# Convolution and rounding in groups of four chunks: ScalarE evicts, GpSimd scales

### What is the reference?

```python
def act_quant(x):
    scale = 127.0 / jnp.clip(jnp.max(jnp.abs(x), axis=-1, keepdims=True), 1e-05)
    return jnp.clip(jnp.round(x * scale), -128, 127) / scale
...
def _L0_ffn_ref(x, w1, conv_w, conv_b, w2):
    ...
    h = bit_linear(x, w1)                  # 1024 -> 4096
    h = depthwise_conv1d(h.transpose(0, 2, 1), conv_w, conv_b)
    h = h.transpose(0, 2, 1)
    h = jax.nn.silu(h)
    return bit_linear(h, w2)               # act_quant(h), 4096 -> 1024

x = x + 0.5 * _L0_ffn_ref(_layernorm(x, axis=-1), ...)
x = x + _L0_attn_ref(_layernorm(x, axis=-1), ...)
x = x + 0.5 * _L0_ffn_ref(_layernorm(x, axis=-1), ...)
```

### What does the change do?

The convolution takes four chunks at a time (`conv_group`). ScalarE does the first tap with the bias out of PSUM, into `ar2`; VectorE does the other two taps over all four chunks, with a drain once per pass of four; ScalarE then does the four Silus. The first product goes through seven PSUM banks instead of two; the banks of a group come free when its edge copies and its Silus are done. In the rounding (`round_hidden_grouped`) GpSimd does the multiplication by the row scale, and VectorE the four other passes, each over four chunks with one drain; `kq4` is a new buffer of four chunks for the integers.

```diff
+    def conv_group(cg, banks, vts, isfirst, w, extra_wait):
+        scr = lambda cl, a, b: ar2[:, cl * 512 + a: cl * 512 + b]
+        for cl in range(4):
...
+                vs1 = k.rec("sc", lambda e, cl=cl, hb=hb, cw2=cw2, cbc=cbc:
+                            e.activation(scr(cl, 0, 512), hb[:, 0:512],
+                                         AF.Identity, bias=cbc, scale=cw2),
+                            wait=wt, inc="sc", drain=(cl == 0))
+        for cl in range(4):
...
+            wt = [("sc", vs1)] if cl == 0 else None
...
+                k.rec("ve", lambda e, cl=cl, hb=hb, cw1=cw1:
+                      e.scalar_tensor_tensor(
+                    scr(cl, 1, 512), hb[:, 0:511], cw1, scr(cl, 1, 512),
+                    ALU.mult, ALU.add), wait=wt, drain=(cl == 0))
...
+        for cl in range(4):
...
+                k.rec("ve", lambda e, cl=cl, hb=hb, cw0=cw0, gv=gv:
+                      e.scalar_tensor_tensor(
+                    gv(2, 512), hb[:, 0:510], cw0, scr(cl, 2, 512),
+                    ALU.mult, ALU.add), drain=(cl == 0))
...
+        k.bar("ve")
+        for cl in range(4):
...
+            vcar = k.rec("ve", lambda e, c=c, hb=hb: e.tensor_copy(
+                hedge[:, c * 2:c * 2 + 2], hb[:, 510:512]), inc="ve")
...
+        for cl in range(4):
...
+            vsil = k.rec("sc", lambda e, c=c, ncol=ncol: e.activation(
+                g[:, c * 512:c * 512 + ncol], g[:, c * 512:c * 512 + ncol],
+                AF.Silu), wait=[("ve", vcar)] if cl == 0 else None,
+                inc="sc", drain=(cl == 0))
...
+    def round_hidden_grouped(w, v_rows, ar2_wait=0):
+        for gi in range(8):
+            h0 = gi * 4
+            for cl in range(4):
+                hc = h0 + cl
+                vpool = k.rec("gp", lambda e, hc=hc, w=w: e.tensor_tensor(
+                    g[:, hc * 512:hc * 512 + w],
+                    g[:, hc * 512:hc * 512 + w], bca[:, 0:w], ALU.mult),
+                    wait=([("ve", v_rows), ("sc", k.v("sc"))]
+                          if (gi == 0 and cl == 0) else None),
+                    inc="gp", drain=(cl == 0))
+            for cl in range(4):
+                hc = h0 + cl
+                k.rec("ve", lambda e, hc=hc, cl=cl, w=w: e.tensor_scalar(
+                    kq4[:, cl * 512:cl * 512 + w],
+                    g[:, hc * 512:hc * 512 + w], 1.0, 512.0, ALU.mult,
+                    ALU.add), wait=[("gp", vpool)] if cl == 0 else None,
+                    drain=(cl == 0))
...
+                HB = [psA, psB, psE, psF, psC, psG, psD]
...
+                    banks = [HB[(cg * 4 + cl) % 7] for cl in range(4)]
...
-                        conv_chunk(c, hb, vt, kind == 0, w)
-                        pb_free[id(hb)] = k.v("ve")
+                        vts.append(vt)
+                    xw = [("gd", v_rpfree), ("ve", k.v("ve"))] \
+                        if cg == 0 else []
+                    conv_group(cg, banks, vts, kind == 0, w, xw)
+                    for cl in range(4):
+                        pb_free[id(banks[cl])] = {"ve": k.v("ve"),
+                                                  "sc": k.v("sc")}
...
-            for hc in range(HCH):
-                vR = round_chunk(
-                    Rh[:, hc * 512:hc * 512 + w],
-                    g[:, hc * 512:hc * 512 + w], w, 0, 0,
-                    [("ve", vbc)] if hc == 0 else None, True, False)
+            vR = round_hidden_grouped(w, vbc, ar2_wait=v_rpfree)
```

More of the change, by code:

```diff
@@ L175, in build @@
     kqs = A("kqs", [128, 512], I32, 20 * KB_)
+    kq4 = A("kq4", [128, 2048], I32, 118 * KB_)
     wfull = A("wfull", [128, 32768], F32, 30 * KB_)
@@ L465, in ln_quant @@
         return vlast
+    def conv_group(cg, banks, vts, isfirst, w, extra_wait):
+        scr = lambda cl, a, b: ar2[:, cl * 512 + a: cl * 512 + b]
+        vs1 = None
+        for cl in range(4):
+            c = cg * 4 + cl
+            hb = banks[cl]
+            cw2 = cw[:, c * 3 + 2:c * 3 + 3]
+            cbc = cb[:, c:c + 1]
+            wt = [("te", vts[cl])]
+            if cl == 0:
+                wt += extra_wait
+            if isfirst:
+                vs1 = k.rec("sc", lambda e, cl=cl, hb=hb, cw2=cw2, cbc=cbc:
+                            e.activation(scr(cl, 0, 511), hb[:, 1:512],
+                                         AF.Identity, bias=cbc, scale=cw2),
+                            wait=wt, inc="sc", drain=(cl == 0))
+            else:
+                vs1 = k.rec("sc", lambda e, cl=cl, hb=hb, cw2=cw2, cbc=cbc:
+                            e.activation(scr(cl, 0, 512), hb[:, 0:512],
+                                         AF.Identity, bias=cbc, scale=cw2),
+                            wait=wt, inc="sc", drain=(cl == 0))
+        for cl in range(4):
+            c = cg * 4 + cl
+            hb = banks[cl]
+            cw1 = cw[:, c * 3 + 1:c * 3 + 2]
+            he1 = hedge[:, c * 2 + 1:c * 2 + 2]
+            wt = [("sc", vs1)] if cl == 0 else None
+            if isfirst:
+                k.rec("ve", lambda e, cl=cl, hb=hb, cw1=cw1:
+                      e.scalar_tensor_tensor(
+                    scr(cl, 0, 511), hb[:, 0:511], cw1, scr(cl, 0, 511),
+                    ALU.mult, ALU.add), wait=wt, drain=(cl == 0))
+            else:
+                k.rec("ve", lambda e, cl=cl, hb=hb, cw1=cw1:
+                      e.scalar_tensor_tensor(
+                    scr(cl, 1, 512), hb[:, 0:511], cw1, scr(cl, 1, 512),
+                    ALU.mult, ALU.add), wait=wt, drain=(cl == 0))
+                k.rec("ve", lambda e, cl=cl, cw1=cw1, he1=he1:
+                      e.scalar_tensor_tensor(
+                    scr(cl, 0, 1), he1, cw1, scr(cl, 0, 1),
+                    ALU.mult, ALU.add))
+        for cl in range(4):
+            c = cg * 4 + cl
+            hb = banks[cl]
+            cw0 = cw[:, c * 3 + 0:c * 3 + 1]
+            he0 = hedge[:, c * 2:c * 2 + 1]
+            he1 = hedge[:, c * 2 + 1:c * 2 + 2]
+            gv = lambda a, b, c=c: g[:, c * 512 + a:c * 512 + b]
+            if isfirst:
+                k.rec("ve", lambda e, cl=cl, hb=hb, cw0=cw0, gv=gv:
+                      e.scalar_tensor_tensor(
+                    gv(1, 511), hb[:, 0:510], cw0, scr(cl, 1, 511),
+                    ALU.mult, ALU.add), drain=(cl == 0))
+                k.rec("ve", lambda e, cl=cl, gv=gv: e.tensor_copy(
+                    gv(0, 1), scr(cl, 0, 1)))
+            else:
+                k.rec("ve", lambda e, cl=cl, hb=hb, cw0=cw0, gv=gv:
+                      e.scalar_tensor_tensor(
+                    gv(2, 512), hb[:, 0:510], cw0, scr(cl, 2, 512),
+                    ALU.mult, ALU.add), drain=(cl == 0))
+                k.rec("ve", lambda e, cl=cl, cw0=cw0, he0=he0, gv=gv:
+                      e.scalar_tensor_tensor(
+                    gv(0, 1), he0, cw0, scr(cl, 0, 1), ALU.mult, ALU.add))
+                k.rec("ve", lambda e, cl=cl, cw0=cw0, he1=he1, gv=gv:
+                      e.scalar_tensor_tensor(
+                    gv(1, 2), he1, cw0, scr(cl, 1, 2), ALU.mult, ALU.add))
+        k.bar("ve")
+        vcar = None
+        for cl in range(4):
+            c = cg * 4 + cl
+            hb = banks[cl]
+            vcar = k.rec("ve", lambda e, c=c, hb=hb: e.tensor_copy(
+                hedge[:, c * 2:c * 2 + 2], hb[:, 510:512]), inc="ve")
+        vsil = None
+        ncol = 511 if isfirst else 512
+        for cl in range(4):
+            c = cg * 4 + cl
+            vsil = k.rec("sc", lambda e, c=c, ncol=ncol: e.activation(
+                g[:, c * 512:c * 512 + ncol], g[:, c * 512:c * 512 + ncol],
+                AF.Silu), wait=[("ve", vcar)] if cl == 0 else None,
+                inc="sc", drain=(cl == 0))
+        return vcar, vsil
@@ new lines, in round_hidden_grouped @@
+    def round_hidden_grouped(w, v_rows, ar2_wait=0):
+        vR = None
+        vpool = None
+        for gi in range(8):
[16 more added lines that the diff above has]
+            for cl in range(4):
+                hc = h0 + cl
+                wcc = None
+                if cl == 0:
+                    wcc = [("gd", ar2_wait)] if (gi == 0 and ar2_wait) \
+                        else []
+                k.rec("ve", lambda e, hc=hc, cl=cl, w=w:
+                      e.scalar_tensor_tensor(
+                    ar2[:, cl * 512:cl * 512 + w],
+                    kq4[:, cl * 512:cl * 512 + w], 512.0,
+                    g[:, hc * 512:hc * 512 + w], ALU.subtract,
+                    ALU.subtract), wait=wcc, drain=(cl == 0))
+            for cl in range(4):
+                k.rec("ve", lambda e, cl=cl, w=w: e.tensor_single_scalar(
+                    ar2[:, cl * 512:cl * 512 + w],
+                    ar2[:, cl * 512:cl * 512 + w], -0.5, ALU.is_le),
+                    drain=(cl == 0))
+            for cl in range(4):
+                hc = h0 + cl
+                vR = k.rec("ve", lambda e, hc=hc, cl=cl, w=w:
+                           e.scalar_tensor_tensor(
+                    Rh[:, hc * 512:hc * 512 + w],
```

(39 more changed lines are left out.)

### Where does the old version spend its time?

One profiled execution on the slowest core, in us unless ns is written; L12 is line 12 of the kernel. 1 busy time (PEld: TensorE's weight loads), 2 busy tenths in 40 slices (PEclk: granted clock), 3 DMA queues, 4 the chain that ended last, 5 costly groups with the idle time before them and its releaser, 6 DMA issues.

```text
span 11156.1 us, 67461 instructions; the slowest of 8 cores (11083.6 to 11156.1 us)
## 1 busy us (share of the span) xinstructions
PE 3939.6 (35%) x16166; PEld 1561.8 (14%) x16166; DVE 6067.2 (54%) x11192; ACT 878.3 (8%) x1470; POOL 80.7 (1%) x99
## 2 busy tenths in 40 slices
PE   0023243423324342344444444333224433333242
PEld 0001011111101111122122212100011111111011
DVE  6675857666585765232232222345476557557765
ACT  0010000101000010101100111010000000000000
POOL 0000000000000000000000000000000000000000
PEclk9986666766667676656656666555577766766676
DMA  2211121212112121200000000111112221321122
GB/s 84 87 57 49 30 57 42 61 42 68 49 31 61 42 57 42 57 4 4 4 4 4 0 4 4 49 38 38 44 43 76 76 57 34 102 61 42 57 79 61
DMA packets 886176, 501.73 MB, mean 45 GB/s; under 512 B 695682, under 2 KB 835394, under 8 KB 882722
## 3 DMA queue, kind: packets, MB, share of 16 engines
q1 hardware_dynamic: 831666, 403.03, 13.5%
q0 software_dynamic: 54128, 94.38, 3.3%
HBM read 423.98 MB, written 83.89 MB: 46 GB/s over the span
## 4 chain that ended last, share of the span: by engine, by line
DVE 50%; PE 24%; issue 8%; DMA 8%; DVEq 4%; ACT 3%; ACTq 1%; another core or an unknown queue 1%; POOLq 0%; SPq 0%
DVE bca L392 4%; PE psA L661 4%; DVEq L72 4%; DVE bca L539 4%; DVE Rh L405 3%; DVE g L385 3%; PE psB L661 3%; PE psA L831 3%; DVE bca L490 3%; DVE kqs L389 3%; DVE bca L395 3%; PE psD L375 3%; DVE bca L493 3%; DVE g L499 3%; PE psB L831 3%
## 5 line engine op out<-in xcount | busy, mean ns | idle before, releaser
L320 PE MATMUL psC<-rows,onesr 1*128 1x512 f32 (+2 forms) x72 | 67.5, 1035 | 1894.5 <-DVE Rh L405 1878.8
L617 PE MATMUL psA<-rp,wba 128*128 128x512 bf16 x1024 | 294.4, 439 | 711.2 <-DVE rp L402 271.2
L661 PE MATMUL psA<-Rh,wba 128*128 128x512 bf16 (+2 forms) x2560 | 511.9, 357 | 88.2 <-DMA wba<-wq2s 87.4
L661 PE MATMUL psB<-Rh,wbb 128*128 128x512 bf16 (+2 forms) x2560 | 474.5, 339 | 75.3 <-DMA wbb<-wq2s 74.6
L831 PE MATMUL psA<-y,wqh 128*128 128x512 bf16 x1024 | 315.2, 464 | 519.4 <-ACT cosf L792 355.4
L539 DVE TENSOR_REDUCE bca<-g 128x512 f32<-128x16384 f32 (+2 forms) x20 | 440.8, 22040 | 22.3 <-ACTq L74 22.3
L511 ACT ACTIVATE g<-g 128x512 f32<-128x512 f32 (+1 forms) x512 | 322.2, 629 | 1536.8 <-DVE hedge L509 1536.6
L385 DVE TENSOR_TENSOR g<-g,bca 128x512 f32<-128x512 f32 (+2 forms) x640 | 374.6, 585 | 61.7 <-issue 2.2
L405 DVE SCALAR_TENSOR_TENSOR Rh<-kqs,bca 128x512 bf16<-128x512 int32 (+2 forms) x640 | 375.3, 586 | 50.0 <-issue 2.1
L392 DVE SCALAR_TENSOR_TENSOR bca<-kqs,g 128x512 f32<-128x512 int32 (+2 forms) x640 | 374.6, 585 | 48.8 <-issue 0.8
L866 DVE COPY vtm<-psT 128x512 bf16<-128x512 bf16 x64 | 27.2, 425 | 686.0 <-PE psT L861 686.0
(11 more groups left out here) (232 smaller groups left out, 7347.3 us busy)
## 6 DMA issues: line engine op xcount, KB each, us to landing
wba<-wq2s SPq DMA_DIRECT2D x80, 1024.0 KB
wbb<-wq2s SPq DMA_DIRECT2D x80, 1024.0 KB
wba<-wq1s SPq DMA_DIRECT2D x64, 1024.0 KB
wbb<-wq1s SPq DMA_DIRECT2D x64, 1024.0 KB
xs<-ar POOLq DMA_DIRECT2D x14, 2048.0 KB, 13.8
wfull<-w1T SPq DMA_DIRECT2D x1, 16384.0 KB
wfull<-w2T SPq DMA_DIRECT2D x1, 16384.0 KB
x4a<-xs SPq DMA_DIRECT2D x8, 2048.0 KB
```

The lines of the kernel that those rows point to most:

```text
L617: wb=wb: e.matmul(hb[:, 0:TT], wb[:, ic * 512 + cl * 128: ic * 512 + cl * 128 + 128], rp[:, ic * 512:(ic + 1) * 512], start=(ic == 0), sto ...
L661: e.matmul(ob_[:, 0:w], wb[:, hc * 128:(hc + 1) * 128], Rh[:, hc * 512:hc * 512 + w], start=(hc == 0), stop=(hc == HCH - 1)),
```

### How long did it take before?

| | before |
|---|---|
| time, median of 3 (range) | 11135.67 us (11128.82 to 11147.9) |
| profiled execution: time, and span of its slowest core | 11157.61 us, 11156.1 us |
| VectorE (DVE) busy | 6067.2 us, 54% |
| TensorE (PE) busy | 3939.6 us, 35% |
| ScalarE (ACT) busy | 878.3 us, 8% |
| GpSimd (POOL) busy | 80.7 us, 1%, nearly all of it issuing transfers |
| chain that ended last | DVE 50%, PE 24%, issue 8%, DMA 8%, DVEq 4%, ACT 3% |
| rounding passes L385, L392, L405 (all windows, x640 each) | 374.6, 374.6, 375.3 us |
| rounding passes L389 and L395, one of 128x512 | 0.427 us each |
| one-column copies L508, L509 | 0.16 us each |
| a ScalarE bias eviction of 128x512 out of PSUM (L1059) | 0.687 us |

### What happened to the run time?

Faster: a run takes 2.3% less time than it did.

The changed kernel takes 10881.5 us (median of 8 runs, 10876.4 to 10890.3) against 11136.6 us: ratio 0.9771, interval 0.9760 to 0.9782, so 255 us less (11136.6 x 0.0229).

A forecast was written before the change was run, and what follows sets the result against it. VectorE was taken to run without a pause in the convolution and rounding of sixteen full windows while TensorE waits. 11136 less 230 (rounding) and 75 (convolution) gave about 10830 us, range 10430 to 11200.

The forecast's parts named there:

- The convolution, said to give 75 us: Convolution stage of full windows: a group of four chunks from 15.6 to 15.0 us, 75 us over 128 groups.
- a chain: Convolution, per group: VectorE's passes, four Silus, the fourth chunk's matmuls, its eviction; 12.5 to 16.3 us, taken as 15.0.
- the 9.3 us that the durations added up to: Convolution: VectorE's own work per group of four chunks after the change, about 9.3 us or somewhat less.
- its upper end of 16.3 us: Convolution: the longest time forecast for a group of four, with matmuls up to 3.57 us.
- The bank wait: Convolution: the next group's fourth chunk needs a bank that only the four Silus release; matmuls up to 3.57 us follow.
- The rounding, said to give 230 us: Rounding in sixteen full windows: 560 us if GpSimd's product cost VectorE nothing, counted as 230 us.
- 2.25 us of VectorE's work per chunk: Rounding: what VectorE keeps of 3.35 us per chunk without one 0.692 us pass and three drains in four.
- the price of two engines at once: Rounding: shared SBUF interfaces slow passes on both engines, taking more than half of the 560 us gain.
- the estimate of 1.1 us for one product: Rounding: GpSimd's time per product, a quarter of 4497 ns for a 2048-element fp32 add; would hide under VectorE.
- The slower side, 11470 us if a chunk's rounding took 4 us: Rounding: both engines hold each other up, 4 us instead of 3.35, nothing won in the convolution; slower 0.14.

### Why was the prediction right in the total, and wrong about GpSimd?

The measured 10881.5 us lies 51 us above the forecast of 10830 us. The direction and the convolution's gain held; the gain in the full windows' rounding was half of what was said, and came from another part of the change. That the total is so near is luck in part: 71 us come from the one-column windows, which the forecast did not count; without them the kernel would have ended some 120 us above it.

**The cause of the gain.** The kernel is faster because VectorE makes its passes over four chunks with one drain instead of four, and each drain left out saves about 0.165 us; in the convolution ScalarE has taken over one of three taps as well, and the convolution as a whole is worth 83 us of stage time. The move of the product to GpSimd works against that. With the product made on VectorE again, in the same grouped passes, the kernel took 0.9602 of the time before, against 0.9771 for the change as it is: the move costs about 190 us. The grouping of the rounding without the move is worth 20.5 us in each of the sixteen full windows (106.7 to 86.2 us), with the same five passes on the same engine. That experiment changes order, drains and buffers together, but its trace parts them: in the new order and buffers a two-input instruction with a drain ahead starts 0.77 us after the one before and a one-input one 0.50 us, as in the kernel before; without the drain it is 0.60 and 0.34 us. The 120 drains that fall away in a window's rounding make 19.8 of the 20.5 us. The new order is what lets them fall away, since neighbours no longer need each other's results.

**The convolution, said to give 75 us: right, with two terms off.** The prediction built a chain (VectorE's two taps, four Silus, the fourth chunk's matmuls that wait for a bank, its eviction) and put a group of four at 15.0 us against 15.6. The trace of the changed kernel has 14.56 us and 83 us over all windows; the new convolution with the old rounding is 69 us faster than before (interval 52 to 85). VectorE's own share is 7.5 us, less than the 9.3 us that the durations added up to, because instructions without a drain overlap: of two one-column ones in a row, each 0.21 us long, the second starts 0.13 us after the first. The rest of the chain, for which 15.0 us left 5.7 us, takes 7.07 us, a little more than the 2.5 + 3.57 + 0.7 = 6.8 us that it named as the most (its upper end of 16.3 us adds up to 16.1). The two errors cancel, which is luck. The bank wait was named rightly: when the banks are released before the Silus, a group takes 12.84 us and the kernel 143 us less than the changed one.

**The rounding, said to give 230 us: wrong.** It gave 112 us in the full windows. Two terms were mis-sized, in opposite directions. First, the drains: the prediction left 2.25 us of VectorE's work per chunk, which takes 0.78 us for the product that leaves and 0.32 us for drains. It priced a drain at the 0.09 us of idle time ahead of a pass, but one that is left out saves about 0.165 us; alone, VectorE needs 65.6 / 32 = 2.05 us per chunk. Second, and larger, the price of two engines at once: it said that of 560 us to be won more than half would go in slower passes, and took off 330 us. Alone, VectorE's four passes would have won (106.7 - 65.6) x 16 = 658 us; with GpSimd beside them 546 us of that were lost. More was lost than the product was worth: GpSimd needs 40.6 us alone for a window's products; with VectorE beside it the two need 99.7 us, and one after the other 106.6 us, so the overlap hides 6.9 us, while the same products cost VectorE only 86.2 - 65.6 = 20.6 us. 40.6 - 6.9 = 33.7 us were paid for 20.6.

The reason given for the price, that the two engines hold each other up, is right, but its condition was misread: the prediction said that nearly all the passes left read two operands in SBUF, and only two of the four do. The other two, the conversion to integers and the comparison, were held up as much, by about 1 us each.

The Trainium skill's GPSIMD Engine Reference (section 3.1) led to the estimate of 1.1 us for one product; the trace has 4.91 / 4 = 1.23 us for GpSimd alone. The Trainium skill's page SBUF — State Buffer (section "Who interferes with whom") calls the port pair that VectorE shares with GpSimd an exclusive lock; a VectorE instruction contends for it when it has two SBUF inputs and the GpSimd instruction reads SBUF, or when it runs in a two-port mode, where the later one is fully blocked. The trace agrees: while both work, they go on in step, four passes in 5.55 us beside four products in 5.47 us, then 6.59 beside 6.51, and each VectorE pass is about 1 us longer than alone (5.55 against 1.43 us for four, 6.59 against 2.50). Whether the one-input passes run in a two-port mode, no view here shows. A pass and a product together take 5.55 / 4 = 1.39 or 6.59 / 4 = 1.65 us, about 0.2 us less than the two apart (0.36 + 1.23 and 0.63 + 1.23 us); over the 28 passes that run beside GpSimd that is most of the 6.9 us of overlap.

**What was left out.** The prediction counted sixteen full windows and not the four one-column ones. A pass of one column lasts only 0.16 us, so a drain weighs more there. In the kernel before, the 32 products of one such window start over 37.3 us, with five passes to a chunk, so passes start 37.3 / 31 / 5 = 0.24 us apart; this is the view of one line:

```profile
L385 DVE TENSOR_TENSOR g<-g,bca x32: 158/159/160, 9530.5 to 9567.8; 128x1 f32<-128x1 f32 x32
```

In the changed kernel's timeline the 16 passes of four chunks take 1.73 us (9329.03 to 9330.76), 0.11 us for each:

```profile
9329.03 0.34 DVE L566 TENSOR_SCALAR kq<-g 128x1 int32<-128x1 f32 x4
9329.44 0.37 DVE L578 SCALAR_TENSOR_TENSOR ar<-kq,g 128x1 f32<-128x1 int32 x4
...
9329.89 0.34 DVE L584 TENSOR_SCALAR ar<-ar 128x1 f32<-128x1 f32 x4
9330.30 0.37 DVE L591 SCALAR_TENSOR_TENSOR Rh<-kq,ar 128x1 bf16<-128x1 int32 x4
...
9330.76 0.34 DVE L566 TENSOR_SCALAR kq<-g 128x1 int32<-128x1 f32 x4
```

The four windows together went from 154 to 83 us, 71 us that made up for a good part of the rounding's missing 118 us. With the product back on VectorE they took 89 us, so 65 of the 71 us are the grouping's too. In the changed kernel two of the four took 15.3 us and the other two 25.7 and 26.9 us; why these took longer stays open.

**The slower side, 11470 us if a chunk's rounding took 4 us.** While both engines work it takes more than that, 23.7 / 4 = 5.9 us (9149.92 to 9173.59 for one group of four). It did not decide because in this program GpSimd never waits for VectorE: it is through with all 32 chunks after 46.7 us, with VectorE not yet done with its second group, and the remaining chunks go at 2.05 us each.

### What carries over to other kernels?

Before a pass is moved from a full VectorE to GpSimd, ask what the remaining passes will cost while GpSimd runs, and compare the two engines' time together with VectorE doing it all: here 99.7 us against 86.2 us. A group's busy time does not show it, since a pass that is held up counts as busy; compare one pass's duration in a stretch with GpSimd and in one without. Where instructions on VectorE follow each other with a drain each, reordering them so that neighbours are independent and drained once was the cheaper gain here. Count such a drain by the step from one start to the next, 0.60 us without against 0.77 us with it, not by the idle time between instructions, and do not forget short passes, where it weighs most.

### What did the runs show of the hardware that was not expected?

- VectorE's one-input passes are held up by GpSimd as much as the two-input ones, by about 1 us each: 5.55 us instead of 1.43 us for four. This includes the comparison in `ar2`, a tile that GpSimd does not touch at all, so it is not the common tile.
- With GpSimd silent, a VectorE instruction of 128x512 without a drain ahead starts 0.60 us (two inputs) or 0.34 us (one input) after the one before, though each lasts 0.69 or 0.42 us; with a drain it is 0.77 and 0.50 us. The drain costs about 0.165 us at either length, about twice the 0.08 us of idle time that the profile shows ahead of a pass.
